# Small changes of order and shape in a twelve-layer kernel: turned convolution, stores by units, x in parts, rotary masks four abreast

## What was changed

- x is loaded in two parts, batches 0 to 7 and the rest; the first layer starts on the first part.
- Layer 1's front: on GpSimd the kernel's products of a unit come after `root` of that unit and before `chosen` and `modulated`; on VectorE `inverse` and `weights` change places with steps of the rounds; the last unit's `chosen` and the two FiLM operations of its `modulated` run on VectorE.
- The convolution is turned: the data's 32 columns are the weights and the Toeplitz tile streams, four channels in four column groups, and transposes turn the result back. Three of eight chunks are loaded during the front, into the spare weight buffer.
- Layer 9: both halves' transposes of the maxima come before one mask over four banks, and the last 16 bf16 products go over four row groups instead of two and two.
- The last layer stores X in units of four batches.

```diff
...
@@ -362,7 +363,9 @@
             k.load_weights(sp, STAGES[0])
-            sp.dma_start(k.X[:], k.x.rearrange("b t d -> t b d")).then_inc(k.x_loaded, 16)
+            xs = k.x.rearrange("b t d -> t b d")
+            sp.dma_start(k.X[:, 0:8, :], xs[:, 0:8, :]).then_inc(k.x_loaded, 16)
+            sp.dma_start(k.X[:, 8:NB, :], xs[:, 8:NB, :]).then_inc(k.x_rest, 16)
             sp.dma_start(k.ctxT[:], k.ctxT_dram).then_inc(k.ctx_loaded, 16)
@@ -390,6 +393,8 @@
             dve.wait_ge(k.x_loaded, 16)
+            if STAGES[0] != 0:
+                dve.wait_ge(k.x_rest, 16)
@@ -397,8 +402,11 @@
         def _(sp):
-            sp.dma_start(k.out.rearrange("b t d -> t b d"), k.X[:]).then_inc(k.stored, 16)
-            sp.wait_ge(k.stored, 16)
+            if 11 in STAGES:
+                sp.wait_ge(k.stored, 16 * (NB // 4))
+            else:
+                sp.dma_start(k.out.rearrange("b t d -> t b d"), k.X[:]).then_inc(k.stored, 16)
+                sp.wait_ge(k.stored, 16)
@@ -561,6 +569,8 @@
                 def with_bias(p):
+                    if stage == 0 and p == 4:
+                        pool.wait_ge(k.x_rest, 16)
                     if p >= 2:
@@ -900,6 +910,8 @@
                         pe.wait_ge(xT_sb, p)
+                    if stage == 0 and p == 4:
+                        pe.wait_ge(k.x_rest, 16)
                     for s in range(2):
@@ -1420,9 +1432,9 @@
-                def mask(banks, kind):
+                def mask(kind):
                     for m in range(4):
-                        for g in banks:
+                        for g in range(4):
                             i = (m + g) % 4
@@ -1434,7 +1446,7 @@
                         pe.wait_ge(o_sb, n)
-                    mask(range(4), 0)
+                    mask(0)
                     for j in range(J):
@@ -1455,7 +1467,7 @@
                                             nm[:, n % 2, 64 * u:64 * u + 64], k.ident_bf[:]).then_inc(nmT_ps, 1)
-                        mask((2 * u, 2 * u + 1), 1)
+                    mask(1)
                     for j in range(J):
@@ -1464,15 +1476,15 @@
                                                  skip_group_check=True)
-                    for u in range(2):
-                        pe.wait_ge(nmT_sb, 2 * n + u + 1)
-                        for j in range(J):
-                            for i in (2 * u, 2 * u + 1):
-                                rows_i = slice(32 * i, 32 * i + 32)
-                                last = nc.tensor.matmul(ring[i][:, P * j:P * j + P], k.sel[rows_i, j, :],
-                                                        nmT[rows_i, n % 2, :], start=False, stop=True,
-                                                        skip_group_check=True)
-                        last.then_inc(exact_ps, 1)
+                    pe.wait_ge(nmT_sb, 2 * n + 2)
+                    for j in range(J):
+                        for i in range(4):
+                            rows_i = slice(32 * i, 32 * i + 32)
+                            last = nc.tensor.matmul(ring[i][:, P * j:P * j + P], k.sel[rows_i, j, :],
+                                                    nmT[rows_i, n % 2, :], start=False, stop=True,
+                                                    skip_group_check=True)
+                            if j == J - 1 and i % 2 == 1:
+                                last.then_inc(exact_ps, 1)
@@ -2451,6 +2463,11 @@
         kernel_stored = sig.one("kernel_stored", 16, 1)
+        CH, AHEAD = 16, 3
+        CHUNKS = P // CH
+        tiles = bass.AP(tensor=kernel_dram, offset=0, ap=[[1, P], [2 * P, P], [1, P]])
+        toe_in = [sig.one(f"toeplitz_loaded{c}", 16, 1).sem for c in range(CHUNKS)]
+        ahead = k.weights[1 - BUFFER[stage]][:, 0:AHEAD * CH * P].rearrange("p (c d l) -> p c d l", c=AHEAD, d=CH)
@@ -2648,6 +2665,9 @@
                         sp.wait_ge(kernel_stored.sem, 16)
+                        sp.wait_ge(kdiff_sb, COARSE)
+                        for c in range(AHEAD):
+                            sp.dma_start(ahead[:, c], tiles[:, CH * c:CH * c + CH, :]).then_inc(toe_in[c], 16)
@@ -2699,6 +2719,8 @@
                             pool.wait_ge(u2_sb, u + 1)
+                            if u == UNITS - 1:
+                                return
                             pool.wait_ge(film_sb, 4 * u + 4)
@@ -2707,13 +2729,12 @@
                                 root(u)
+                            if u < COARSE:
+                                kernel_products(u)
+                            if 1 <= u < UNITS:
+                                chosen(u - 1)
                             if u >= 1:
-                                chosen(u - 1)
                                 modulated(u - 1)
-                            if u == 0:
-                                kernel_products(0)
-                            if u + 1 < COARSE:
-                                kernel_products(u + 1)
@@ -2894,12 +2915,34 @@
+                        def last_unit_chosen():
+                            u = UNITS - 1
+                            dve.wait_ge(w_sb, u + 1)
+                            for j in range(4):
+                                i = 4 * u + j
+                                dve.wait_ge(am_ps, i - 1)
+                                nc.vector.tensor_tensor(
+                                    diag[:, j % 2], k.w("ident").unsqueeze(1).to_broadcast([P, heads, P]),
+                                    den[:, 2, j, :].unsqueeze(2).to_broadcast([P, heads, P]),
+                                    ALU.mult).then_inc(diag_sb, 1)
+                                dve.wait_ge(exl_sb, i + 1)
+                                nc.vector.tensor_tensor(ex[:, u % 2, j], ex[:, u % 2, j], exl[:, j % 2],
+                                                        ALU.subtract).then_inc(p_sb, 1)
+
+                        def last_unit_modulated():
+                            u = UNITS - 1
+                            dve.wait_ge(u2_sb, u + 1)
+                            dve.wait_ge(film_sb, 4 * u + 4)
+                            nc.vector.tensor_tensor(xg[:], xh[:, u % 2], film[:, :, 0:DM], ALU.mult).then_inc(u3_sb, 1)
+                            dve.wait_ge(u3_sb, u + 1)
+                            nc.vector.tensor_tensor(xg[:], xg[:], film[:, :, DM:2 * DM], ALU.add).then_inc(u_sb, 1)
+
                         for u in range(UNITS):
                             for r in range(rounds):
                                 best(u, r, 0)
+                                best(u, r, 1)
                                 if r == 1 and u >= 1:
-                                    weights(u - 1)
-                                best(u, r, 1)
+                                    inverse(u - 1)
                                 if r == 0:
@@ -2907,9 +2950,9 @@
                                     shifted(u)
+                                    if u >= 1:
+                                        weights(u - 1)
                                 replaced(u, r, 1)
-                                if r == 0 and u >= 1:
-                                    inverse(u - 1)
                                 if r == 2:
@@ -2917,6 +2960,8 @@
                                                 ALU.add).then_inc(kernel_sb, 1)
+                        last_unit_chosen()
+                        last_unit_modulated()
@@ -3018,50 +3063,71 @@
         with ExitStack() as ctx:
-            CH = 16
-            toeplitz = ctx.enter_context(nc.sbuf_tensor(f"{name}_toeplitz", [P, 2, CH, P], F32))
-            toe_in = sig.pair("toeplitz_loaded", 16)
-            conv_ps, conv_sb = sig.pair("conv_ps"), sig.pair("conv_sb")
-
-            tiles = bass.AP(tensor=kernel_dram, offset=0, ap=[[1, P], [2 * P, P], [1, P]])
+            def sb(what, shape, dt=F32):
+                return ctx.enter_context(nc.sbuf_tensor(f"{name}_conv_{what}", shape, dt))
+
+            def event(what):
+                return sig.one("conv_" + what, 1, 1).sem
+
+            toeplitz = sb("toeplitz", [P, CHUNKS - AHEAD, CH, P])
+            turned = sb("turned", [P, 2, 4 * P])
+            C_bank, T_bank = k.bank[0:2], k.bank[2:4]
+            conv_ps, conv_sb, back_ps, back_sb = event("ps"), event("sb"), event("back_ps"), event("back_sb")
+
+            def taps_of(c):
+                return ahead[:, c] if c < AHEAD else toeplitz[:, c - AHEAD]
             with nc.Block() as block:
                 @block.sync
                 def _(sp):
-                    for c in range(P // CH):
-                        s, turn_of = c % 2, c // 2
-                        if turn_of:
-                            sp.wait_ge(conv_ps[s].sem, turn_of)
-                        sp.dma_start(toeplitz[:, s], tiles[:, CH * c:CH * c + CH, :]).then_inc(toe_in[s].sem, 16)
+                    for c in range(AHEAD, CHUNKS):
+                        sp.dma_start(taps_of(c), tiles[:, CH * c:CH * c + CH, :]).then_inc(toe_in[c], 16)
                 @block.scalar
```

(61 more changed lines are left out.)

## The program it belongs to

```python
# layer 1 (L0_xattn), in outline: top-32 text attention, FiLM, a long convolution over the 128 positions, an MLP
x = _layernorm(x + _L0_xattn_ref(x, ctx_768, ...))
# layer 9 (L3_attn): 16 heads of 64, rotary embedding, causal mask
q = rotary_embedding(q, seq_len, HEAD_DIM)
k = rotary_embedding(k, seq_len, HEAD_DIM)
scores = jnp.einsum('bqhd,bkhd->bhqk', q, k) * scale
scores = jnp.where(mask, scores, NEG_INF)
weights = jax.nn.softmax(scores, axis=-1)
out = jnp.einsum('bhqk,bkhd->bqhd', weights, v)
# layer 11 (L3_ffn), the last: two experts of eight by batch, GELU
gates = jax.nn.softmax(masked, axis=-1)
expert_out = jax.nn.gelu(jnp.einsum('bsd,eod->beso', x, expert_w) + expert_b[None, :, None, :], approximate=False)
x = _layernorm(x + jnp.einsum('be,beso->bso', gates, expert_out))
```

## Baseline

| what | value |
| --- | --- |
| median of 3 runs | 3341.97 us (3335.53 to 3344.9) |
| profiled execution, and its span | 3350.59 us, 3348.8 us |
| busy: PE, DVE, ACT, POOL | 83%, 58%, 41%, 40% |
| first work of the first layer begins | 18.08 us |
| front of layer 1, tail after the last top-32 round | 602.5 to 635.6 us |
| convolution, first matmul to last | 641.97 to about 697 us |
| Toeplitz chunk, from issue to landing | 5.6 us, 1 MB |
| last store, from issue to landing | 8.7 us, 2 MB |

### One profiled run, no edit

The page is one execution under the profiler, slowest core; times in us unless marked ns, Lnnn a source line. Parts: engine busy times, 40 slices in busy tenths (PEclk is TensorE's granted clock), DMA queues, the critical chain, the costliest instruction groups (busy, mean ns, idle before and its releaser), DMA issues. The chain is left out here.

```text
span 3348.8 us, 78574 instructions
## 1 busy us (share of the span) xinstructions
PE 2769.4 (83%) x31778; PEld 1977.5 (59%) x31785; DVE 1937.7 (58%) x5109; ACT 1384.9 (41%) x3112; POOL 1326.9 (40%) x1389
## 2 busy tenths in 40 slices
PE   6982666776666899799899997798979999978985
PEld 3551333564443677566699985565447777755665
DVE  5997999035545344466554444465766565645665
ACT  3552565235333555344322222454134444435544
POOL 3542565144211111444333333454644343424545
PEclk9996677568677899899899998899899999988988
DMA  3000000210000000100000000000000000000000
GB/s 102 2 3 1 1 1 1 64 48 1 1 7 18 16 2 2 40 3 3 8 1 1 1 1 1 17 2 27 17 5 2 2 2 2 2 8 2 3 1 26
DMA packets 24453, 37.29 MB, mean 11 GB/s; under 512 B 568, under 2 KB 21184, under 8 KB 23232
## 3 DMA queue, kind: packets, MB, share of 16 engines
q1 hardware_dynamic: 24096, 32.30, 3.0%
HBM read 30.07 MB, written 2.23 MB: 10 GB/s over the span
## 5 line engine op out<-in xcount | busy, mean ns | idle before, releaser
L1193 POOL TENSOR_TENSOR L_attn__qk<-L_attn__turned 128x512 f32<-128x512 f32 x128 | 161.5, 1273 | 314.6 <-DVE L_attn__turned L1304 314.6
L4250 PE MATMUL psum<-L_ffn__e_hT,weights 128*128 128x256 f32 x1024 | 244.6, 382 | 0.0
L777 DVE TENSOR_REDUCE L_xattn__nm<-psum 128x8 bf16<-128x1024 f32 x128 | 156.4, 1225 | 149.5 <-PE psum L970 143.3
L1304 DVE TENSOR_TENSOR L_attn__turned<-psum,weights 128x1024 f32<-128x1024 f32 x128 | 153.5, 1219 | 106.2 <-PE psum L1411 103.3
L4250 PEld LDWEIGHTS psum<-L_ffn__e_hT,weights 128*128 128x128 f32 x1024 | 186.7, 192 | 20.5
L4104 DVE TENSOR_TENSOR L_ffn__e_a<-L_ffn__e_sg,psum 128x512 f32<-128x512 f32 x128 | 88.0, 688 | 176.3 <-ACT L_ffn__e_sg L4096 176.3
L4096 ACT ACTIVATE L_ffn__e_sg<-psum 128x512 f32<-128x512 f32 x128 | 76.4, 597 | 258.7 <-PE psum L4250 258.7
L717 ACT ACTIVATE L_xattn__pT<-psum 128x1024 f32<-128x1024 f32 x128 | 124.0, 1021 | 58.7 <-PE psum L998 58.7
L4263 PEld LDWEIGHTS psum<-weights,L_ffn__e_a 128*128 128x128 f32 x1024 | 134.3, 191 | 7.3 <-DVE L_ffn__e_a L4104 0.7
L1411 PE MATMUL psum<-L_attn__xT,weights 128*128 128x256 f32 x512 | 136.2, 399 | 2.0 <-DVE L_attn__turned L1304 1.3
L4263 PE MATMUL psum<-weights,L_ffn__e_a 128*128 128x128 f32 x1024 | 135.0, 275 | 0.5 <-DVE L_ffn__e_a L4104 0.5
(11 more groups left out here) (669 smaller groups left out, 7657.9 us busy)
## 6 DMA issues: line engine op xcount, KB each, us to landing
L_xattn__toeplitz<-s4d_kernel SPq DMA_DIRECT2D x8, 1024.0 KB, 5.6
weights<-pack SPq DMA_DIRECT2D x1, 3328.0 KB, 11.0
weights<-pack SPq DMA_DIRECT2D x1, 3140.0 KB, 10.3
weights<-pack SPq DMA_DIRECT2D x1, 2370.0 KB, 9.0
out_dram<-X SPq DMA_DIRECT2D x1, 2048.0 KB, 8.7
weights<-pack SPq DMA_DIRECT2D x1, 1732.5 KB, 10.5
ctxT<-ctxT_in SPq DMA_DIRECT2D x1, 1536.0 KB, 22.0
weights<-pack SPq DMA_DIRECT2D x1, 1376.0 KB, 5.5
```

The costliest lines, as they stand in the source:

```text
L777: nc.vector.tensor_reduce(nm[:, n % 2, :].rearrange("p (g c) -> p g c", g=4)[:, 2 * u:2 * u + 2, 0:4], scores[u].rearrange("p g (i q) -> p ...
L1193: nc.gpsimd.tensor_tensor(qk[:, p % 2, u], turned[:, g % 2, :, 0:2 * P], turned[:, g % 2, :, 2 * P:4 * P], ALU.add).then_inc(qk_sb, 1)
L1304: nc.vector.tensor_tensor(turned[:, g % 2], proj[u % 2].unsqueeze(1).to_broadcast([P, 2, 4 * P]), k.w(name + "rope").rearrange("p (t q) -> ...
L4250: last = nc.tensor.matmul(bank[g % 2][:, 256 * c:256 * c + 256], k.w(name + w)[:, o:o + P], hT, start=True, stop=True)
```

## Forecast, written ahead of the run

Taken stretch by stretch: weight loads bound the old convolution, TensorE the rotary stage, VectorE the top-32. Savings of 32 + 11 + 4 + 6 + 3 + 2.5 = 58.5 us gave 3284 us, range 3262 to 3304.

## On the chip

The kernel now needs 1.8% less time.

The changed kernel takes 3282.20 us (median of 4 runs, 3278.61 to 3283.79), the kernel before, timed beside it, 3339.26 us (3335.53 to 3344.9). The ratio is 0.9817, 95% interval 0.9803 to 0.983: 57 us less. The two profiled executions have spans of 3348.8 and 3279.6 us; that is 69 us, since the profiled one of before was a long one (3350.59 us).

The account below looks back on a forecast made before the run.

Parts of the forecast that it names:

- The convolution takes 30 us in place of 62, with TensorE at 16 to 32 us and the loads at 19 to 26 us: Convolution: turned products at half clock beside five chunks loading inside, three ahead hidden in the tail before; 32 us less.
- Slower if the narrow products do not run abreast, and if GpSimd's products hold TensorE back by several us a unit: Convolution near 80 us at 0.5 us a product, and softmax weights delayed in the front; about 3370 us, chance 0.02 slower.
- Layer 9, 0.35 us in each of 32 rounds, 11 us: Rotary stage, PE-bound: one mask group fewer and the last 16 products four abreast save 11 us.
- First layer starts 4 us earlier, not more, because SyncE is held by the issue of ctxT: Kernel start: waiting for part of x instead of all until 18.1 us; ctxT's issue until 13.6 us limits the gain.
- Last store 6 us cheaper: Kernel end: a last store of a quarter-megabyte takes about 3 us where the old one took 8.7 us.
- Top-32: the new order saves 3 us: Front of layer 1: VectorE is saturated, so reordering the work gives only 3 us.
- Last unit's products on VectorE save 2.5 us: Tail of layer 1's front: moving the last unit's products to VectorE shortens it by 2.5 us.

## Looking back

### Why the prediction was right, and where its steps missed

The prediction, 3284 us (3262 to 3304), met a measured 3282.2 us. The main cause of the gain is the turned convolution with its chunks loaded ahead: with the old convolution put back into the changed kernel it took 3316.5 us, 34 us more, and the stretch was 62.0 us in place of 24.8. With the products turned and no chunk loaded ahead the stretch was 35.6 us, so about 26 us belong to the turned products and 11 us to the loads ahead. Loads alone could not have given this: TensorE was busy for 54.8 of the old convolution's 62 us, which leaves them 7. The rest is the masks of layer 9 (11 to 14 us), the store by units (6.5 to 8 us) and x in parts (4 us). The front of layer 1 gave no gain that the runs can show. That the total came within 2 us of the forecast is in part luck: the convolution gave 5 us more than its term and the last layer 2 us more, and the front of layer 1 gave between nothing and 3 us of its 5.5. The steps, one by one:

- **The convolution takes 30 us in place of 62, with TensorE at 16 to 32 us and the loads at 19 to 26 us: mechanism right, one term mis-sized.** It took 24.8 us. The loads were sized rightly: the last five chunks landed within 21 us of their issue, the first three were there (8.9 us each in the tail in front), and three more chunks cost 10.8 us, 291 GB/s, where 205 to 280 had been taken. The term that was too large is TensorE's at half clock, which drew the sum up to 30: it was busy for 16.7 us, since four transposes took 1.11 us at half clock and not about 2, and the clock went to the full level inside the stretch (0.88 over it, against 0.50 before). The loads were the bound: with GpSimd's old order put back in the front, TensorE happened to be at 0.67 in the convolution and busy for 20.2 us, and the stretch was 25.6 us; with no chunk ahead it was 35.6 us. The Trainium skill, "TensorEngine Tiling (Array Packing)", Performance Considerations, describes this very step: with a streamed dimension of 32, swap the two operands and tile the columns four times. The traces agree that it works; for the factor of up to 4 that the page's Overview gives, they show 2.06 (16 products in 2.57 us one after another, 1.25 us abreast).
- **Slower if the narrow products do not run abreast, and if GpSimd's products hold TensorE back by several us a unit: wrong in both prices.** Made to run one column group after another, the products cost 2 us in the stretch and nothing measurable in the kernel (3283.3 us). The forecast's 0.5 us a product at half clock was near what the old products took, with 128 columns of weights (54.8 us for 128 of them, 0.43 us each); with 32 columns, even one after another, a product took 0.26 us at half clock and 0.16 us at full clock. And VectorE waited for TensorE's scores 12.9 us in all, against 7.2 before: less than 1 us more in each of eight units.
- **Layer 9, 0.35 us in each of 32 rounds, 11 us: the sum right, its parts not.** The stage went from 556.1 to 544.8 us (542.0 to 542.4 in four other runs of the same code). One mask less gave 0.31 us a round; the two transposes of 64 columns now stand back to back and take 0.17 us together where each took that alone, another 0.17 us, which the sum did not have; the last 16 products over four row groups, which the sum counted in, gave nothing: 0.34 and 0.33 us, and 542.5 us for the stage with them put back against 542.4. With only masks and transposes put back the stage took 555.8 us. The 0.48 us a round would be 15 us; 11 to 14 came.
- **First layer starts 4 us earlier, not more, because SyncE is held by the issue of ctxT: right.** 18.1 to 14.2 us, with that issue ending at 13.6 us before and 13.8 after. This and the next are read from the traces; no run undid them.
- **Last store 6 us cheaper: right.** From its issue to the end it was 9.1 us and is about 2.6; the whole stage lost 8.0 us, and what the other 1.5 us are stays open.
- **Top-32: the new order saves 3 us: wrong.** The stretch up to the kernel's store grew from 305.5 to 310.9 us and was 309.9 to 312.3 us in every kernel with both new orders. With VectorE's new order alone (GpSimd's put back) it was 311.1 us: VectorE's wait for the scores fell from 12.9 to 7.2 us, but it now waited 22.7 us for GpSimd's `rstd`. With GpSimd's new order alone it was 307.6 us, 2.1 more than before, no more than kernels with the same front differ among themselves. So the cost is VectorE's new order, as far as one profile of each kernel shows; which of its moved operations carries it stays open.
- **Last unit's products on VectorE save 2.5 us: about right, and hidden by the clock.** The tail fell from 32.5 to 24.4 us, 8.1 us. 4.3 us of that is TensorE's clock in the four FiLM rounds: 13.1 us before, most of it at half clock (3.36 us a round), and 8.9 us after, at full clock (2.19 us a round). The same rounds took 8.9 to 12.2 us in six kernels with these products on VectorE, and 11.9 us with them back on GpSimd, so that part cannot be put down to the products. The tail without those rounds was 15.3 to 15.9 us in the six, 18.6 us with the products back on GpSimd and 19.4 us before: about 3 us. The front as a whole went from 338.0 to 335.3 us, where 5.5 us less was forecast; but four profiles of the same front have 335.3 to 338.3 us, so no gain is shown.

### What to carry to other kernels

Where a matmul's weights are the wide operand and its columns the narrow one, turn it: it is priced by a row of the same shape elsewhere in the same trace, and the next bound (here the loads, 0.84 of DMA time) is looked for at once, since it decides whether more speed on TensorE is worth anything. In these kernels a block starts only when the last issue of the one before is out, so price an earlier load by the issue that ends last (13.8 us here, and the first layer at 14.2). A shorter wait of a busy engine (7.2 us in place of 12.9 here) is not a shorter stretch until the stretch's own length says so: a longer wait had come up elsewhere. And before a few us are put down to an edit, look at how much the same stretch varies among kernels that have it unchanged: the front of layer 1 by 3 us here.

### What the runs showed of the hardware

- Untouched layers differ from run to run by whole steps, with the same instructions. The linear attention took 141.9 us at a granted clock of 0.76 before and 138.4 us at 0.80 after; in the six experiments it was 138.7 to 138.8 in two and 141.8 to 141.9 us in four. These are the two levels, 1.2 and 2.4 GHz, in different mixtures.

```profile
958.30:1100.20 141.90, 91.05 (x705) 50.12 (x705) 81.95 (x276) 58.90 (x152) 20.93 (x27) 0.76 0.03 11
```

```profile
912.60:1051.00 138.40, 86.99 (x705) 48.36 (x705) 81.78 (x276) 58.88 (x152) 20.98 (x27) 0.80 0.03 11
```

The first line is of before, the second of the changed kernel. The Trainium skill, "TensorE: Matmul & The Clock Gate", Part 1, has two levels of the clock, set by how busy the array has been, and says that the point of change varies from run to run; the traces agree that the same instructions run in different mixtures of the two. The kernel with VectorE's old order was 8 us faster in its median than the changed one, with a front of the same length. For such a kernel a difference of that size in the total says nothing of one stretch; the stretch's own length does.

- A busy share near 1 did not by itself bring the full clock. The old convolution kept TensorE busy for 54.8 of 55.0 us at 0.50 before, and for 54.8 of 62.0 us at 0.50 when put back. The turned one began at 0.50 and had reached the full level some 6 us after its start.

- A weight load's record did not shrink in proportion to its columns. In layer 9 before, at a granted clock of 0.98, f32 loads of 32, 64 and 128 columns took 109, 137 and 192 ns on the mean: 55 ns for the last 64 columns, 28 ns for the 32 before them, and some 80 ns that stay. The Trainium skill, "TensorE: Matmul & The Clock Gate", LDWEIGHTS, has the load's time in proportion to the columns, by which 32 columns would take a quarter of the time of 128; these records have 0.57 of it, and the measurement decides. Records overlap, so they are no cost by themselves: 32 such loads of 32 columns stood within 0.81 us in that layer.
